# A state-space mixer and a mixture of experts: where the last block's output products stand in TensorE's order

### What does this kernel compute?

```python
for e in range(NUM_EXPERTS):
    c = jnp.sum(jnp.where(sf == e, wf, 0.0), axis=1)
    lo_up = LORA_ALPHA * (xt @ up_A[e].T @ up_B[e].T)
    lo_gate = LORA_ALPHA * (xt @ gate_A[e].T @ gate_B[e].T)
    h_e = jax.nn.silu(base_up + lo_up) * (base_gate + lo_gate)
    ch = c[:, None] * h_e
    mixed_h = mixed_h + ch
    lora_down = lora_down + LORA_ALPHA * (ch @ down_A[e].T @ down_B[e].T)
out = mixed_h @ w_down.T + lora_down
...
x = x + out
```

### What does the change do?

For the draining steps alone, the call of `output` is replaced. Its 68 matmuls of hidden tiles are issued tile by tile at the ends of the draining steps 0 to 3, behind the adapter products of those steps, each tile behind a wait for that tile alone, for all four groups of 128 tokens. Only the first matmul of each bank has the start flag. The 12 matmuls of the adapter sums are issued in step 4 behind the wait for `z_l`. The matmuls are the same 80; other blocks call `output` as before.

```diff
--- before.py
+++ after.py
@@ -1484,13 +1484,14 @@
 
             return (hi, slice(LAST, 2 * LAST)) if h % HT == FULL else (lo, slice(0, P))
 
-        def down_passes(pe, out, hi, lo, w_h, w_l, h, start, stop, swap):
+        def down_passes(pe, out, hi, lo, w_h, w_l, h, start, stop, swap, skip=False):
 
 
             terms = [(hi, w_h), (hi, w_l)] if h == FULL else [(hi, w_h), (lo, w_h), (hi, w_l)]
             for m, (x, w) in enumerate(terms):
                 a, b = (x, w) if swap else (w, x)
-                last = pe.matmul(out, a, b, start=start and m == 0, stop=stop and m == len(terms) - 1)
+                last = pe.matmul(out, a, b, start=start and m == 0, stop=stop and m == len(terms) - 1,
+                                 skip_group_check=skip)
             return last
 
         def walk(eng, step):
@@ -1582,6 +1583,29 @@
                             down_passes(pe, out, mix_h[:, h, tok], mix_l[:, h, tok],
                                         wd_h[:, h, :], wd_l[:, h, :], h, h == 0, False, True)
                         last = three_passes(pe, out, z_h[:, tok], z_l[:, tok], db_h[:], db_l[:], False, True)
+                    last.then_inc(fin_done, 1)
+
+            def output_by_tiles(hidden):
+
+
+                for h in hidden:
+                    if h == 0:
+                        pe.wait_ge(amf_done, 4 * NBLK)
+                        pe.wait_ge(fin_evac, 2 * (NBLK - 1))
+                    pe.wait_ge(mixl_done, HT * (NBLK - 1) + h + 1)
+                    for q in range(TPB):
+                        tok = slice(q * P, (q + 1) * P)
+                        down_passes(pe, ps_a[q // 2][:, (q % 2) * DM:(q % 2 + 1) * DM], mix_h[:, h, tok], mix_l[:, h, tok],
+                                    wd_h[:, h, :], wd_l[:, h, :], h, h == 0 and q % 2 == 0, False, True, True)
+
+            def output_last():
+
+                pe.wait_ge(zl_done, NBLK)
+                for b in range(2):
+                    for q in (2 * b, 2 * b + 1):
+                        tok = slice(q * P, (q + 1) * P)
+                        last = three_passes(pe, ps_a[b][:, (q % 2) * DM:(q % 2 + 1) * DM], z_h[:, tok], z_l[:, tok],
+                                            db_h[:], db_l[:], False, q % 2 == 1, True)
                     last.then_inc(fin_done, 1)
 
             def step(n, h, k):
@@ -1612,10 +1636,9 @@
                         last = three_passes(pe, out[:], b_h[:, hid], b_l[:, hid],
                                             am_h[k][:, a, :], am_l[k][:, a, :], False, True)
                     last.then_inc(ug0_done, 1)
-                if h == 4 and live(n - 1, NBLK):
-
-                    if live(n, NBLK):
-                        pe.wait_ge(amf_done, 4 * (n + 1))
+                if h == 4 and live(n, NBLK) and live(n - 1, NBLK):
+
+                    pe.wait_ge(amf_done, 4 * (n + 1))
                     output(n - 1, 1 - k)
                 if live(c - 1, STEPS):
 
@@ -1640,6 +1663,11 @@
                         last = down_passes(pe, ps_d[r][:], ch_h[r][hh % 2][:], ch_l[r][hh % 2][:],
                                            da_h[:, hh, :], da_l[:, hh, :], hh, hh == 0, hh == HT - 1, False)
                     last.then_inc(da_done, 1)
+                if not live(n, NBLK):
+
+                    output_by_tiles({0: (0,), 1: (1, 2), 2: (3, 4), 3: (5,)}.get(h, ()))
+                    if h == 4:
+                        output_last()
 
             a_x(0, 0)
             walk(pe, step)
```

### Where does the old version spend its time?

One profiled execution on the slowest core, in us unless ns is written; L12 is line 12 of the kernel. 1 busy time (PEld: TensorE's weight loads), 2 busy tenths in 40 slices (PEclk: granted clock), 3 DMA queues, 4 the chain that ended last, 5 costly groups with the idle time before them and its releaser, 6 DMA issues. The chain is left out here.

```text
span 1938.9 us, 34132 instructions
## 1 busy us (share of the span) xinstructions
PE 1830.7 (94%) x11718; PEld 1614.7 (83%) x11718; DVE 1466.9 (76%) x2462; ACT 1132.0 (58%) x2013; POOL 1387.3 (72%) x1862
## 2 busy tenths in 40 slices
PE   5879999999999999999999999997965999999997
PEld 5867888888888888888888888886964788888886
DVE  7877887887888787888788888775564677777874
ACT  5966666666666666666666666664432433333442
POOL 4877888888788888888888888884442565656663
PEclk9989999999999999999999999999987999999998
DMA  5455345234333334334424333324655221222100
GB/s 165 172 171 132 76 92 111 63 89 100 74 89 94 80 77 97 89 76 99 89 66 108 78 74 89 74 54 116 199 193 173 72 66 50 61 54 59 60 22 22
DMA packets 139519, 180.43 MB, mean 93 GB/s; under 512 B 44609, under 2 KB 84833, under 8 KB 139361
## 3 DMA queue, kind: packets, MB, share of 16 engines
q1 hardware_dynamic: 139360, 178.42, 35.3%
HBM read 135.62 MB, written 42.76 MB: 92 GB/s over the span
## 5 line engine op out<-in xcount | busy, mean ns | idle before, releaser
L437 POOL TENSOR_SCALAR hd_dec<-hd_cum,hd_cumT 128x256 f32<-128x256 f32 (+1 forms) x1024 | 419.9, 428 | 187.7 <-DVE hd_ps_dt L939 184.9
L443 POOL TENSOR_TENSOR hd_dec<-hd_dec,hd_mask 128x512 f32<-128x512 f32 x256 | 330.7, 1292 | 21.3
L781 ACT ACTIVATE hd_m_h<-hd_ps_v 128x384 fp32r<-128x384 f32 x256 | 125.8, 491 | 338.0 <-DVE hd_ps_v L939 338.0
L552 PE MATMUL hd_ps_v<-hd_bc 128*128 128x128 f32 (+1 forms) x1536 | 283.2, 261 | 2.2 <-DVE hd_m_l L947 2.2
L929 DVE TENSOR_TENSOR hd_bc<-hd_ps_v,hd_bc 128x512 fp32r<-128x512 f32 x256 | 176.8, 691 | 140.0 <-ACT hd_bc L768 140.0
L552 PE MATMUL hd_ps_dt<-hd_bc 128*128 128x128 f32 (+1 forms) x1536 | 282.5, 261 | 0.0
L552 PEld LDWEIGHTS hd_ps_v<-hd_bc 128*128 128x128 f32 x1536 | 248.7, 189 | 13.3 <-issue 3.4
L1723 POOL TENSOR_TENSOR ffn_ch_f<-ffn_ch_f,ffn_wbc 128x512 f32<-128x512 f32 (+1 forms) x96 | 160.1, 1671 | 138.5 <-DVE ffn_ch_f L1792 131.7
L569 PE MATMUL hd_ps_v<-hd_m_h,hd_vp 128*64 128x256 f32 (+1 forms) x1024 | 256.7, 251 | 1.5 <-DVE hd_m_l L947 1.5
L552 PEld LDWEIGHTS hd_ps_dt<-hd_bc 128*128 128x128 f32 x1536 | 246.1, 189 | 0.0
L567 PE MATMUL hd_ps_v<-hd_m_l,hd_vp 128*32 128x256 f32 (+1 forms) x1024 | 234.6, 251 | 0.0
(11 more groups left out here) (262 smaller groups left out, 4784.1 us busy)
## 6 DMA issues: line engine op xcount, KB each, us to landing
hd_cum<-cum_scratch SPq DMA_DIRECT2D x64, 1024.0 KB, 8.8
hd_w_raw<-w_bc SPq DMA_DIRECT2D x32, 256.0 KB, 7.7
vT_scratch<-hd_vs SPq DMA_DIRECT2D x16, 512.0 KB, 2.9
val_scratch<-hd_vtok SPq DMA_DIRECT2D x16, 512.0 KB, 2.7
hd_vst<-val_scratch SPq DMA_DIRECT2D x128, 64.0 KB, 8.2
hd_vT<-vT_scratch SPq DMA_DIRECT2D x64, 128.0 KB, 6.6
y_scratch<-hd_yst SPq DMA_DIRECT2D x128, 64.0 KB, 2.6
out_yb<-y_scratch SPq DMA_DIRECT2D x64, 128.0 KB, 2.8
```

Of the source, the lines that this page charges most:

```text
L437: last = pool.tensor_scalar(dec[t % 3][:, s, c * SEQ:c * SEQ + w], cum[k][:, j, s * SEQ + c * P:(s + 1) * SEQ], ncumT[:, tile, g * GH + j: ...
L443: pool.tensor_tensor(tri, tri, mask[:].unsqueeze(1).unsqueeze(1).broadcast_to([P, 2, 2, P]), ALU.add).then_inc(msk_done, 1)
L552: return pe.matmul(ps_c[s][:, c * SEQ:c * SEQ + SEQ - c * P], bc[t % 2][:, keys, 0, own], bc[t % 2][:, queries, 1, seen], start=c == 1 and ...
```

### How fast was the old version?

| | before |
|---|---|
| median of 3 runs | 1939.19 us (1935.36 to 1939.84) |
| the profiled execution | 1940.7 us, span 1938.9 us |
| TensorE (PE) busy | 1830.7 us (94%) |
| weight loads (PEld) | 1614.7 us (83%) |
| VectorE (DVE) busy | 1466.9 us (76%) |
| ScalarE (ACT) busy | 1132.0 us (58%) |
| GpSimd (POOL) busy | 1387.3 us (72%) |
| granted TensorE clock, mean | 0.977 |

### What was predicted before the run?

It took the 80 output matmuls behind z_l to bound the end: 12.5 us becoming 1.4 to 2.6 removes 9.9 to 11.1 us, less half a microsecond for stores, about -10.3 us: 1928.9 us, between 1925.0 and 1932.5.

### Did it help?

| | before | after |
|---|---|---|
| median of 6 runs | 1939.05 us (1935.36 to 1939.84) | 1926.47 us (1923.72 to 1929.93) |
| the profiled execution | 1940.7 us, span 1938.9 us | 1923.72 us, span 1921.9 us |
| TensorE (PE) busy | 1830.7 us (94%) | 1821.8 us (95%) |
| GpSimd (POOL) busy | 1387.3 us (72%) | 1387.6 us (72%) |
| granted TensorE clock, mean | 0.977 | 0.982 |

A forecast was written before the change was run, and what follows sets the result against it.

The forecast's parts named there:

- What bounds the end: Behind the last block, TensorE waits 4.74 us for z_l, then runs all 80 output matmuls, 12.5 us, on the end-setting chain.
- Room for the 68: Ahead of z_l: 68 matmuls need 8.2 us, idle TensorE leaves 8.2 us, the last done shortly before z_l at 1922.9.
- The clock: TensorE's clock ahead of z_l expected to stay high, since 0.89 and 0.50 stood in mostly idle stretches now filled.
- the 12 that stay: Twelve matmuls remain behind z_l: 1.4 us at the high clock, about 2.6 at the low one.
- the two last stores leave almost together: At the program's end, the last stores leaving almost together take an estimated half a microsecond off the gain.
- The way to no change: Clock falls to half; tiles 1 and 2 delay z_l some 4 us; about 3.5 us left, 1935.6 us; no-change chance 0.07.

### Why was the prediction right?

The main cause: behind the last block's last adapter sum z_l stood 80 matmuls, 12.45 us in which nothing else was left to do. The change leaves 12 of them there, 1.70 us. The tail, from a common mark in the last block (GpSimd's first weighting operation after the output of the block before) to the end, fell from 36.95 to 26.26 us, by 10.69 us. The forecast was 10.3 us less, 1928.9 us. The measured ratio of 0.9944 (0.993 to 0.9957) on 1939.05 us is 10.9 us less (8.3 to 13.6), and the measured median is 1926.47 us. With all 80 put back behind z_l, in the new order and with the new code, the ratio to the kernel before was 1.0003 (0.9989 to 1.0017).

- **What bounds the end.** The prediction put the whole output of the last block on the chain behind z_l. That held: in both kernels the first matmul behind z_l starts 21.1 us after the mark, and everything that the change gives lies behind that point.
- **Room for the 68.** It counted 8.2 us of idle TensorE against 8.2 us of matmuls and about a microsecond more at the start, and expected the last of the 68 shortly before z_l. It ended 1.0 us ahead of z_l, and z_l came no later. With the 68 left out altogether the first matmul behind z_l still started 21.1 us after the mark, and the tail was 27.36 us, no shorter than with them.
- **The clock.** It expected the granted clock to stay high because TensorE would be busy. The clock was 1.00 in the two stretches ahead of z_l that before had 0.89 and 0.50. With matmuls without a use in the waiting time of the kernel before, its 80 output matmuls took 9.83 instead of 12.45 us. So of the 10.7 us between these two executions some 2.6 are the clock, and 9.83 - 1.70 = 8.1 are the 68 matmuls at 0.12 us. The prediction did not name the clock as a part of the gain; it is in the sum because the 12.5 us from which the price of the last 12 was taken had been run in part at the low clock.
- **Two sizes that were off, and luck.** The prediction priced the 12 that stay at 1.4 us at the high clock (12 x 0.12); they took 1.70. It took half a microsecond off the gain because the two last stores leave almost together; from the end of the last addition to the end of the span it was 1938.9 - 1936.23 = 2.67 us before and 1921.9 - 1919.16 = 2.74 us after, so 0.07. The two errors work against each other: its own terms at the high clock that it expected give 11.1 - 0.5 = 10.6 us, beside 10.69 in the traces. The 10.3 that it states lies between the low and the high clock for the last 12 (9.4 to 10.6) and is not worked out further. That the traces came so near is in part luck also because the low clock's share of the 12.45 us varies: with all 80 put back they took 11.23 us in the profiled execution, and against that the gain would have been 9.4 us.
- **The stores.** The Trainium skill, "DMA: Bandwidth & Descriptors", section "Anatomy of one DMA — SWDGE (gpsimd) path", says that a DMA has a fixed cost of about 2.0 us, mostly the wait for the confirmation of the write. It gives this for transfers issued by GpSimd, and these stores are issued by SyncE, so no run here tests that figure; in the traces a store of 256 KB landed 2.1 us after its issue before, and 2.2 after, with the other store beside it.
- **The way to no change** that it named, a low clock that lets the moved matmuls delay z_l by 4 us, did not come about: the clock stayed at 1.00, and z_l was not delayed.
- **What the prediction did not speak of.** The two profiled executions differed by 17.0 us of span, 6.3 us of it ahead of the mark. The same mark lay at 1901.95 us in the kernel before and at 1896.24 in the kernel before with only matmuls without a use added behind it, and at 1900.41 us in the changed kernel with its matmuls put back: it moves by some 6 us from run to run whatever the code, and explains nothing of the change. What sets it in a run was not followed further.

That the wait for each tile by itself is needed, and not only the separation of the adapter sums, shows in the run with one wait for all six tiles: 33.07 us of tail, 3.9 us gained instead of 10.7.

### What carries over to other kernels?

At the end of a program, look at what stands behind the last wait of the chain, and move out of it whatever does not need the operand that comes last; a sum over several operands in one accumulator can be ordered by when each becomes ready, with a wait for each. Work that goes into an engine's waiting time can pay twice on TensorE, since the matmuls behind the wait then run at the high clock: here 8.1 us by the move and 2.6 by the clock, which stood at 1.00 where it had been 0.76 in the mean. Compare tails of two traces from a common mark near the end, not from the start: here 6.3 of 17.0 us of difference lay ahead of the mark and had nothing to do with the change.

### What did the runs show of the hardware that was not expected?

How long the matmuls ran at the low clock after TensorE had waited differed between runs with almost the same work ahead: 5.9 us in the kernel before, after a wait of 4.7 us; 3.15 us with its 80 matmuls in the new order behind z_l, after a wait of the same length; 2.9 us with the 68 behind one wait for all six tiles, after a wait of 2.1 us. The 80 matmuls took 12.45, 11.23 and 11.12 us. A gain that rests on the clock is therefore known here to about a microsecond from one trace, not better. Why the low clock lasted so differently was not tested.
